# An attention block on one core: the second weight product in three passes, its low parts made by GpSimd

### What is the reference?

```python
xn = group_norm(x, gn_gamma, gn_beta)              # 32 groups
q = conv1x1(xn, wq, bq).reshape(B, C, H * W)
k = conv1x1(xn, wk, bk).reshape(B, C, H * W)
v = conv1x1(xn, wv, bv).reshape(B, C, H * W)
energy = jnp.einsum('bci,bcj->bij', q, k) * C ** (-0.5)
attn = jax.nn.softmax(energy, axis=-1)
out = jnp.einsum('bij,bcj->bci', attn, v).reshape(B, C, H, W)
out = conv1x1(out, wp, bp)
return out + residual
```

### Which lines change?

M too is made in three passes. ScalarE copies the high parts of wv and wp into buffers that hold other data later (`wv_hi`, `wv_lo` are M's own buffers), and GpSimd subtracts the low parts, chunk 0 ahead of the first image's `root` and chunks 1 to 3 after it. TensorE runs all high-by-high matmuls of M first, then by chunk the two passes with low parts. The first half of the first image's U goes by chunks of x instead of output chunks. wv is loaded from SyncE's queue instead of ScalarE's; ScalarE starts with a one-element copy; its copies of G and its splitting of x are interleaved in another order, as are VectorE's centring and splitting.

```diff
+        wv_hi, wv_lo = ms_hi, ms_lo
+        wpt_hi = up_lo[:, 0, KC * C:2 * KC * C].rearrange("p (k c) -> p k c", c=C)
+        wpt_lo = up_lo[:, 1, 0:KC * C].rearrange("p (k c) -> p k c", c=C)
...
             for k in range(KC):
+                sp.dma_start(w_v[:, k, :], wv[k * P:(k + 1) * P, :]).then_inc(s_wv[k], 16)
                 sp.dma_start(w_pt[:, k, :], wpt[k * P:(k + 1) * P, :]).then_inc(s_wpt[k], 16)
...
+            def weight_low(k):
+                pool.wait_ge(s_mwhi, 2 * k + 1)
+                nc.gpsimd.tensor_tensor(wv_lo[:, k, :], w_v[:, k, :], wv_hi[:, k, :].bitcast(F32),
+                                        ALU.subtract).then_inc(s_mwlo, 1)
+                pool.wait_ge(s_mwhi, 2 * k + 2)
+                nc.gpsimd.tensor_tensor(wpt_lo[:, k, :], w_pt[:, k, :], wpt_hi[:, k, :].bitcast(F32),
+                                        ALU.subtract).then_inc(s_mwlo, 1)
...
             pool.wait_ge(s_const, 5)
+            weight_low(0)
             root(0)
+            for k in range(1, KC):
+                weight_low(k)
             root(1)
...
             def first():
-                for half in range(2):
+                pe.wait_ge(s_graw, 4)
+                for k in range(KC):
+                    pe.wait_ge(s_wlo, 2 if k < KH else 4)
+                    pe.wait_ge(s_xlo, k + 1)
                     for chunk in range(KC):
-                        first_u(half, chunk)
+                        first_u(0, chunk, k)
+                for chunk in range(KC):
+                    pe.wait_ge(s_wlo, KC + chunk + 1)
+                    for k in range(KC):
+                        first_u(1, chunk, k)
...
             for k in range(KC):
-                pe.wait_ge(s_wv[k], 16)
-                pe.wait_ge(s_wpt[k], 16)
+                pe.wait_ge(s_mwhi, 2 * k + 2)
                 for g in range(KC):
-                    last = nc.tensor.matmul(ps[:, 4 + g, :], w_v[:, k, g * P:(g + 1) * P], w_pt[:, k, :],
-                                            start=(k == 0), stop=(k == KC - 1))
+                    nc.tensor.matmul(ps[:, 4 + g, :], wv_hi[:, k, g * P:(g + 1) * P], wpt_hi[:, k, :],
+                                     start=(k == 0), stop=False)
+            for k in range(KC):
+                pe.wait_ge(s_mwlo, 2 * k + 2)
+                for g in range(KC):
+                    cols = slice(g * P, (g + 1) * P)
+                    nc.tensor.matmul(ps[:, 4 + g, :], wv_hi[:, k, cols], wpt_lo[:, k, :], start=False, stop=False)
+                    last = nc.tensor.matmul(ps[:, 4 + g, :], wv_lo[:, k, cols], wpt_hi[:, k, :], start=False,
+                                            stop=(k == KC - 1))
                     if k == KC - 1:
                         last.then_inc(s_m, 1)
-            pe.wait_ge(s_wlo, KC)
             first()
...
-            for k in range(KC):
-                act.dma_start(w_v[:, k, :], wv[k * P:(k + 1) * P, :]).then_inc(s_wv[k], 16)
+            act.wait_ge(s_const, 1)
+            nc.scalar.activation(row_sum[:, 0:1], prob[:, 0, 0:1], ACT.Copy)
...
+            for k in range(KC):
+                act.wait_ge(s_wv[k], 16)
+                nc.scalar.activation(wv_hi[:, k, :], w_v[:, k, :], ACT.Copy).then_inc(s_mwhi, 1)
+                act.wait_ge(s_wpt[k], 16)
+                nc.scalar.activation(wpt_hi[:, k, :], w_pt[:, k, :], ACT.Copy).then_inc(s_mwhi, 1)
...
+            copy_g("A11")
+            higher_g(0, "A11")
+            copy_g("A21")
+            higher_g(1, "A21")
+            copy_g("A12")
+            copy_g("A22")
             act.wait_ge(s_vec, 16)
-            for k in range(KC):
-                split_x(0, k)
+            split_x(0, 0)
+            split_x(0, 1)
+            higher_g(2, "A12")
+            higher_g(3, "A22")
+            split_x(0, 2)
+            split_x(0, 3)
             for g in range(KC):
-                act.wait_ge(s_m, g + 1)
+                act.wait_ge(s_m, KC)
                 nc.scalar.activation(ms_hi[:, g, :], ps[:, 4 + g, :], ACT.Copy).then_inc(s_whi, 1)
...
-            centre(0)
+            gains(0)
+            centre((0, 1))
+            split_x(0, 0)
+            centre((2, 3))
+            split_x(0, 1)
             lower_g(2, "A12")
             lower_g(3, "A22")
-            for k in range(KC):
-                split_x(0, k)
+            split_x(0, 2)
+            split_x(0, 3)
```

More of the change, by code:

```diff
@@ L172, in build @@
         s_o = sem("s_o")
+        s_mwhi, s_mwlo = sem("s_mwhi"), sem("s_mwlo")
         s_whi = sem("s_whi")
@@ L578, in o_by_key, with first_u @@
                         last.then_inc(s_vfree, 1)
-            def first_u(half, chunk):
-                if half == 1:
-                    pe.wait_ge(s_wlo, KC + chunk + 1)
+            def first_u(half, chunk, k):
                 pix = slice(half * HN, (half + 1) * HN)
-                for k in range(KC):
[L585 to L591, removed]
+                block = f"A{chunk // KH + 1}{k // KH + 1}"
+                last = three(ps[:, KC * half + chunk, :], u_left(0, block, k % KH, chunk % KH),
+                             u_left(1, block, k % KH, chunk % KH), x_hi[:, k, pix], x_lo[:, k, pix],
+                             k == 0, k == KC - 1)
+                if k == KC - 1:
+                    last.then_inc(s_u0, 1)
             def first_scores(n):
@@ L878, in _, with copy_g @@
                 nc.scalar.activation(tv_hi[:, KC + k, :], w_q[:, k, :], ACT.Copy).then_inc(s_gwhi, 1)
-            for n, name in enumerate(("A11", "A21", "A12", "A22")):
+            for k in range(KC):
[3 more added lines that the diff above has]
+                nc.scalar.activation(wpt_hi[:, k, :], w_pt[:, k, :], ACT.Copy).then_inc(s_mwhi, 1)
+            def copy_g(name):
                 half, k = int(name[1]) - 1, KH * (int(name[2]) - 1)
@@ L883, in _, with higher_g @@
                                      scale=SCALE).then_inc(s_graw, 1)
+            def higher_g(n, name):
                 act.wait_ge(s_graw, n + 1)
                 nc.scalar.activation(g_block(0, name), g_raw(name), ACT.Copy).then_inc(s_whi, 1)
-            act.wait_ge(s_vec, 16)
-            for k in range(KC):
-                split_x(0, k)
+            copy_g("A11")
[4 more added lines that the diff above has]
+            copy_g("A22")
+            act.wait_ge(s_vec, 16)
+            split_x(0, 0)
[4 more added lines that the diff above has]
+            split_x(0, 3)
             for g in range(KC):
-                act.wait_ge(s_m, g + 1)
+                act.wait_ge(s_m, KC)
                 nc.scalar.activation(ms_hi[:, g, :], ps[:, 4 + g, :], ACT.Copy).then_inc(s_whi, 1)
@@ L943, in group_stats, with gains @@
                 group_mean(s + 8, ex, var)
-            def centre(b):
+            def gains(b):
                 dve.wait_ge(s_rstd, b + 1)
@@ L948, in centre @@
                 dve.wait_ge(s_gain, b + 1)
-                for k in range(KC):
+            def centre(chunks):
+                for k in chunks:
                     nc.vector.tensor_scalar(x_in[:, k, :], x_in[:, k, :], mean[:, 2 * k:2 * k + 1], gain[:, k:k + 1],
@@ L1200, in finish @@
                 if has_next:
-                    centre(b + 1)
+                    gains(b + 1)
+                    centre(range(KC))
                 result(b, 0, 1)
```

### What did one profiled run look like?

The page is one execution under the profiler, slowest core; times in us unless marked ns, Lnnn a source line. Parts: engine busy times, 40 slices in busy tenths (PEclk is TensorE's granted clock), DMA queues, the critical chain, the costliest instruction groups (busy, mean ns, idle before and its releaser), DMA issues.

```text
span 2003.8 us, 26887 instructions
## 1 busy us (share of the span) xinstructions
PE 1997.3 (100%) x8766; PEld 1645.4 (82%) x8766; DVE 1608.5 (80%) x2844; ACT 786.1 (39%) x1207; POOL 20.8 (1%) x41
## 2 busy tenths in 40 slices
PE   9999999999999999999999999999999999999999
PEld 6888888888888888888888888888888888888887
DVE  7787888878888788787878888788887888878872
ACT  3234435244352443425334253443434434244340
POOL 0000000000000000000000000000000000000000
PEclk9999999999999999999999999999999999999999
DMA  4452634436254463534625445263443625446243
GB/s 168 162 195 105 220 117 157 157 126 223 94 172 138 145 216 120 156 132 150 205 110 179 148 135 187 105 220 115 151 163 124 222 95 171 140 144 218 79 150 103
DMA packets 182697, 306.58 MB, mean 153 GB/s; under 512 B 16784, under 2 KB 147856, under 8 KB 174480
## 3 DMA queue, kind: packets, MB, share of 16 engines
q1 hardware_dynamic: 181232, 303.12, 44.9%
q10 hardware_dynamic: 1440, 3.15, 0.4%
HBM read 201.34 MB, written 104.86 MB: 153 GB/s over the span
## 4 chain that ended last, share of the span: by engine, by line
PE 99%; ACTq 0%; DVE 0%; ACT 0%; issue 0%
PE ps L429 33%; PE ps L431 33%; PE ps L430 33%; PE ps L684 1%; ACTq L872 0%; ACTq L868 0%; DVE tv_lo L1338 0%; ACT L876 0%; ACTq L870 0%; DVE blocks_in L1168 0%; ACT tv_hi L876 0%
## 5 line engine op out<-in xcount | busy, mean ns | idle before, releaser
L429 PE MATMUL ps<-up_hi,tv_hi 128*128 128x512 f32 x1024 | 398.3, 389 | 0.0
L430 PE MATMUL ps<-up_lo,tv_hi 128*128 128x512 f32 x1024 | 398.3, 389 | 0.0
L431 PE MATMUL ps<-up_hi,tv_lo 128*128 128x512 f32 x1024 | 398.3, 389 | 0.0
L769 ACT ACTIVATE up_hi<-blocks_in 128x1024 fp32r<-128x1024 f32 x128 | 135.7, 1060 | 271.0 <-DMA blocks_in<-scratch 270.9
L430 PEld LDWEIGHTS ps<-up_lo,tv_hi 128*128 128x128 f32 x1024 | 192.2, 188 | 40.0
L431 PEld LDWEIGHTS ps<-up_hi,tv_lo 128*128 128x128 f32 x1024 | 192.2, 188 | 39.9
L429 PEld LDWEIGHTS ps<-up_hi,tv_hi 128*128 128x128 f32 x1024 | 192.2, 188 | 39.8
L789 ACT ACTIVATE tv_hi<-x_in 128x512 fp32r<-128x512 f32 x120 | 75.4, 633 | 318.2 <-DVE x_in L964 197.7
L429 PE MATMUL ps<-ms_hi,x_hi 128*128 128x512 f32 x512 | 199.2, 389 | 0.0
L430 PE MATMUL ps<-ms_lo,x_hi 128*128 128x512 f32 x512 | 199.2, 389 | 0.0
L431 PE MATMUL ps<-ms_hi,x_lo 128*128 128x512 f32 x512 | 199.2, 389 | 0.0
(11 more groups left out here) (171 smaller groups left out, 3369.6 us busy)
## 6 DMA issues: line engine op xcount, KB each, us to landing
scratch<-blocks_out SPq DMA_DIRECT2D x512, 128.0 KB, 3.4
blocks_in<-scratch SPq DMA_DIRECT2D x128, 512.0 KB, 3.7
x_in<-x SPq DMA_DIRECT2D x62, 512.0 KB, 5.0
res<-x SPq DMA_DIRECT2D x64, 256.0 KB, 3.6
blocks_in<-x SPq DMA_DIRECT2D x64, 256.0 KB, 3.7
out<-res SPq DMA_DIRECT2D x64, 256.0 KB, 2.6
out<-blocks_in SPq DMA_DIRECT2D x64, 256.0 KB, 2.5
ms_hi<-sum_parts SPq DMA_DIRECT2D x15, 1024.0 KB, 5.5
```

What stands on the lines that cost most here:

```text
L429: nc.tensor.matmul(acc, left_hi, right_hi, start=start, stop=False, skip_group_check=adds)
L430: nc.tensor.matmul(acc, left_hi, right_lo, start=False, stop=False, skip_group_check=adds)
L431: return nc.tensor.matmul(acc, left_lo, right_hi, start=False, stop=stop, skip_group_check=adds)
L769: nc.scalar.activation(pt_tile(up_hi, n), fetched(n), ACT.Copy).then_inc(s_pthi, 1)
```

### How fast was the old version?

| what | value |
|---|---|
| time, median of 3 runs | 2005.23 us (2005.21 to 2005.43) |
| profiled execution: time, and span of the trace | 2005.62 us, 2003.8 us |
| TensorE busy | 1997.3 us (100%) |
| VectorE busy | 1608.5 us (80%) |
| ScalarE busy | 786.1 us (39%) |
| GpSimd busy | 20.8 us (1%) |
| chain that ended last | PE 99% |
| granted TensorE clock | 1.0 |

### What was expected?

TensorE was taken as the bound; at most 3.6 us could be won, mostly lost waiting for GpSimd, leaving a 0.8 us gain, and partial hindrance with VectorE made it near +1 us: 2006.0 us, range 2002.8 to 2009.2.

### What happened to the run time?

New time over old: 1.0021, so close to no change.

The changed kernel takes 2009.69 us (median of 12 runs, 2008.65 to 2011.45) against 2005.53 us before on the same chips (2005.20 to 2006.26): a ratio of 1.0021, 95% interval 1.0013 to 1.0028. That is 4.16 us slower, above the range that was given.

What follows compares the result with a forecast made beforehand.

Steps and rivals of the forecast that it cites:

- The two engines would hinder each other "in part": First image's centring and x_lo beside GpSimd's subtracts: partial hindrance adds two or three operations, total near +1 us.
- strongest way to the slow side: Subtracts and VectorE alternate strictly: TensorE's product 3 us late, VectorE 6 us late adding 1.5; about 2009.7 us, one in eight.
- The root of the variance would come about 1 us sooner: First image's rstd on GpSimd, ended at 23.20 us before, was to end at about 22.2 us.
- The sum had M end at 31.2 us: M's end: 22.2 + six subtracts of 1.2 = 29.4, plus 1.8 for eight low matmuls: 31.2 against 31.96 us.
- Three passes save 2.9 us of matmul time: Second weight product on TensorE: 48 matmuls at 0.23 us, 11.0 us, instead of 13.89 as plain float32.
- The early table load would take away a wait of 0.70 us: ScalarE's table load goes ahead of the data, which should remove TensorE's 0.70 us wait in the first product.
- GpSimd's subtract at 1.2 us: Each low-part subtract, moving three tiles, judged from a 0.52 us memset: 0.5 to 1.6 us, taken as 1.2.

### Why was the prediction wrong?

**The main cause.** Six of GpSimd's eight subtracts stand behind the first image's reciprocal root of the variance (`root`). They fall into the stretch in which VectorE centres the first x and makes its low parts, and there the two engines run such operations nearly one after the other. VectorE begins its low parts of the first U 6.5 us late (54.70 instead of 48.20 us), the first scores on TensorE start 4.22 us late (57.80 instead of 53.58 us), and the kernel takes 4.16 us more. With the six subtracts left out it took 2004.21 us; with all of them kept but TensorE not waiting for them, 2009.99 us, as much as the changed kernel. So VectorE's delay is enough for the loss by itself. TensorE's own waits for the low parts, 2.67 us the longest, with a granted clock of 0.50 (1.2 GHz) behind it, come to the same point by another road: the scores at 57.80 us do not wait for VectorE, which had U ready about 0.3 us before them (an estimate: the scores could go 2.8 us after the start of U's low parts in the runs in which they did wait). That TensorE's waits alone would cost as much was not run.

**The two engines would hinder each other "in part", two or three operations, and the sum would be near +1 us: this step failed.** They took turns, an operation at a time. A gain of 128x4 elements went from 0.16 to 1.22 us, two centrings from 1.54 to 3.42, a low part of x (x_lo) from 1.28 to 2.29, and subtracts from 1.27 to between 1.71 and 2.26; with VectorE made to wait for the last subtract, every one of these was back at its time alone. VectorE's operations from the gain to the second x_lo took 11.45 us instead of 6.2, and the six subtracts 9.8 instead of 7.4. The exclusion was not quite whole: the twelve operations that met, 12.1 us by their times alone, took 10.3 us together. The Trainium skill, SBUF — State Buffer, section Who interferes with whom, says that an operation of VectorE with two SBUF inputs, or in its two-port mode, and one of GpSimd that reads SBUF exclude each other for a whole instruction. These durations agree, but for that small overlap. The prediction had strict alternation as its strongest way to the slow side, with 2009.7 us, and gave it one in eight. VectorE was busy without a break there before the change, from 23.23 to 32.39 us, with just such operations, so the subtracts had no gap to fall into.

**Of VectorE's 6.5 us the collision is 5.2.** The rest is 0.6 us by which the gain started later and 0.7 us that the new order of centring and splitting costs (9.8 us from the gain to the end of the last x_lo with M put back as one float32 product, 9.2 before). This rest alone would not have shown: before the change VectorE stood 2.6 us ahead of the scores (an estimate: U's low parts from 48.20 us, 2.8 us to be ready, scores at 53.58).

**The root of the variance would come about 1 us sooner: wrong too.** GpSimd ended it at 23.82 us instead of 23.20, and the sum had taken 22.2. VectorE's statistics began at 14.25 instead of 13.31 us, behind low parts that wait for ScalarE and for loads of wq; in the other runs with the root in that place it ended between 22.5 and 23.8 us. The sum had M end at 31.2 us and it ended at 36.03: 1.6 us for the root, 0.2 for the price of the subtracts, 2.3 for the collision, and 0.7 behind the last subtract, 0.6 of it by the lower clock. Even without the collision M would have ended near 33.0 us, an estimate from these terms, about 1 us later than before, and not 0.8 us sooner.

**Three passes save 2.9 us of matmul time: right, within 0.2 us.** Without the six subtracts M took 11.2 us (17.17 to 28.34) instead of 13.89. But the term was booked as if it could reach the end. With M at its best, TensorE waited 1.14 us for VectorE's low parts of U, and the kernel gained 1.3 us, with an interval that holds no change.

**The early table load would take away a wait of 0.70 us: half right.** That wait went, but ScalarE then stood 2.4 us for a load of wq, and M started 0.25 us sooner. With M put back as one float32 product and all else of the change kept, the kernel took 2005.45 us against 2005.54: this part is worth nothing that can be measured.

**GpSimd's subtract at 1.2 us, between 0.5 and 1.6: right when alone.** It measures 1.26 to 1.30 us. The Trainium skill, GPSIMD Engine Reference, section 3.1, gives 4497 ns for a two-input add of 2048 elements a partition; a quarter is 1.1 us, an estimate a little under this trace.

**The parts of the slow case were not as described.** It had TensorE 3 us late with M, VectorE 6 us late, and 1.5 us on top of M's delay from VectorE. VectorE's 6 us came near the 6.5 measured, but TensorE was 4.1 us late with M, 0.6 us of it from the lower clock behind its wait, and VectorE added nothing on top: the two delays overlap, they do not add up. That its 2009.7 us came out as measured was luck.

**Order alone does not mend it.** With all eight subtracts ahead of the first image's root, M ended near 29.2 us, but the subtracts then held up VectorE's small statistics, the scores waited for VectorE until 57.26 us, and the kernel took 2008.79 us.

### What carries over to other kernels?

Before giving GpSimd elementwise work on SBUF, look at what VectorE does in that very stretch. If it is busy with operations like these (subtracts of two SBUF inputs, centring and scaling by a scalar a partition), charge both engines: here six subtracts, 7.4 us alone, cost VectorE 5.2 us and themselves took 2.3 us longer. A shorter product for TensorE pays only down to the next engine's chain, so read how far that chain stands ahead of TensorE at the next meeting point; here it was 2.6 us. And when two delays end at the same point, take each wait away alone where the kernel allows it: only the run without TensorE's waits showed that they were not needed for the loss.

### What did the hardware show that was not expected?

- Size did not protect an operation: VectorE operations on four elements a partition, 0.16 us alone, took up to 1.22 us beside a subtract. Transposes (0.21 us), the reduce between them (0.19) and the batch statistics (4.84 us for eight, as before) ran beside the subtracts undisturbed, the first two in the run with all subtracts ahead of the root.
- In the changed kernel a wait of 2.67 us of TensorE was followed by half clock from about 27.8 us, 1.5 us after work had begun again; after a wait of 2.73 us ahead of the scores, in the run in which TensorE did not wait for subtracts, the granted clock stayed at 1.00, and after one of 2.41 us, in the run in which VectorE waited for the last subtract, it was 0.50 from the first matmul on. The length of the wait alone does not tell.
- The runs of the changed kernel spread over 2.8 us, those of before over 1.1. In the trace, ScalarE's first copies now wait for loads of wq (2.37, 0.61 and 0.79 us). That alone does not make the spread: with M put back as one float32 product these waits stood too (1.74, 0.90 and 0.82 us), and the runs spread over 1.3 us. What does make it stays open.
